# Two of six 256 KB input loads moved from the sync queue to ScalarE's queue, in a gated cross-attention block with a ternary feed-forward

## The chip, the cores and the metric

The kernel runs as one program on the 8 cores of one Trainium2 chip. Each core works on its own share of the rows, with no exchange between cores. The metric is the device time of the slowest core in microseconds (us). Engines are called PE or TensorE (matrix products), DVE or VectorE, ACT or ScalarE, POOL or GpSimd, and SP or SyncE, which only issues transfers here. A queue is a stream of transfers that one engine issues: SP has one, ScalarE has another.

## The reference, cut to what matters

```python
def reference(x, ctx_2048, g_xattn, g_ffn, w_gate, w_up, w_down):
    # x: (4, 512, 512), ctx_2048: (4, 512, 512), w_gate, w_up: (2048, 512), w_down: (512, 2048)
    x = x + tanh(g_xattn[0]) * xattn(layernorm(x), ctx_2048)
    x = x + tanh(g_ffn[0]) * ffn(layernorm(x), w_gate, w_up, w_down)
    return x

def xattn(x, weight):
    xq = quant_dequant_act_1x128(x)            # fp8 e4m3, one scale per row and 128 columns
    wq = quant_dequant_weight_128x128(weight)  # fp8 e4m3, one scale per 128 x 128 block
    return einsum('emk,enk->emn', xq, wq)

def ffn(h, w_gate, w_up, w_down):
    gate = h_bitlinear(h, w_gate)
    up = h_bitlinear(h, w_up)
    return h_bitlinear(silu(gate) * up, w_down)

def h_bitlinear(x, w):
    xq = act_quant(fwht(x))     # Hadamard transform, then 8 bits with one scale per row
    wq = weight_quant(w)        # ternary: round(w / mean|w|) clipped to -1..1
    return einsum('bsh,oh->bso', xq, wq)
```

## The kernel before, in words

Each core has 256 rows of x as two tiles of 128 x 512 (`x_sb[:, 0]` and `x_sb[:, 1]`, 256 KB each), and the context of its batch, transposed, as four blocks of 128 x 512 (`ctx_sb`, 256 KB each). The three weight matrices come as four quarters of 1 MB each (`raw`). The identity and the Hadamard matrix are 64 KB each, the gates two numbers. Every tensor stays in SBUF.

The program is written out by hand for each engine, and each engine runs its list in order; waits are semaphores, one for each load. The order of the loads is the order of their issues. SP issues both tiles of x (line 306), the four context blocks (line 308), the Hadamard matrix (line 309), then the twelve weight quarters (line 312), without a wait between them, and later stores the output (line 317). ScalarE issues the identity (line 434) and the gates (line 435) at the head of its list.

The work in the head of the kernel:

- `first_total(t)` on ScalarE (line 468) copies tile t of x to `x_c` and sums its rows; it waits for the tile's load. `first_mean(t)` on VectorE (lines 679, 680) makes the mean. `centred(t)` on ScalarE (line 473) takes it off. `first_squares(t)` (line 478) sums the squares. ScalarE's list is `first_total(0)`, `gates_limited`, `identity_narrowed`, `centred(0)`, `first_total(1)`, `first_squares(0)`, `centred(1)`, `first_squares(1)`, and so on (lines 576 to 583), after a table load and a one-column warm-up (line 575).
- `first_variance(t)` on VectorE (line 684), the inverse square root on GpSimd (line 329), then `x_step(t)` on VectorE (lines 693 to 697) make the fp8 scales of x.
- `ctx_maximum(k)` on VectorE (line 673) reads context block k when it has landed. Two blocks together are turned on TensorE (line 1082) and made into scales. VectorE's list is `first_mean(0)`, `x_maximum(0)`, `first_mean(1)`, `first_variance(0)`, `ctx_maximum(0)`, `x_step(0)`, `first_variance(1)`, `x_maximum(1)`, `x_step(1)`, `ctx_maximum(1)`, `ctx_maximum(2)`, and so on (lines 958 to 968).

After it come the fp8 rounding of x and of the context, x turned on TensorE (line 1119), the product with the context (line 1130), the second layer norm, and the feed-forward. Between these, ScalarE and VectorE sum |w| of each weight quarter (`w_abs`, lines 440 and 956; `w_abs(0, 3)` reads the first half of the gate's last quarter) and round the weights to -1, 0 and 1.

Of the kernel before, what the change touches and what calls it, by code (L numbers as in the profile page):

```python
# [46 lines left out]
def gated_cross_block(nc, x, ctx_t, gates, w_gate, w_up, w_down, hadamard, identity, out):  # L47


    T = x.shape[0]  # L50
    D = x.shape[2]
    KB = D // P
    QUARTERS, _, QW = w_gate.shape
    FF = QUARTERS * QW * P // D
    OB = FF // P
# [13 lines left out]
    with es:  # L69
        def sb(name, shape, dt=F32):  # L70
            return es.enter_context(nc.sbuf_tensor(name, shape, dt))

        def sem(name):
            return es.enter_context(nc.semaphore(name))
# [6 lines left out]
        x_sb = sb("x_sb", [P, T, D])  # L81
        x_c = sb("x_c", [P, T, D])
        stage = sb("stage", [P, T * FF])
        ctx_sb = sb("ctx_sb", [P, KB * D])
# [22 lines left out]
        def tiles(ap, n):  # L107
            return ap.rearrange("p (t n) -> p t n", t=n)
# [43 lines left out]
        x_loaded = [sem(f"x{t}_loaded") for t in range(T)]  # L152
        ctx_loaded = [sem(f"ctx{k}_loaded") for k in range(KB)]
# [27 lines left out]
        def quarter(t, m, k):  # L181
            return t[:, m, QW * k:QW * (k + 1)]
# [119 lines left out]

        @block.sync
        def _(sp):
            for t in range(T):
                sp.dma_start(x_sb[:, t, :], x[t]).then_inc(x_loaded[t], 16)
            for k in range(KB):
                sp.dma_start(tiles(ctx_sb[:, :], KB)[:, k, :], ctx_t[k]).then_inc(ctx_loaded[k], 16)
            sp.dma_start(had[:, :], hadamard).then_inc(had_loaded, 16)
            for m, w in enumerate((w_gate, w_up, w_down)):  # L310
                for k in range(QUARTERS):
                    sp.dma_start(quarter(raw, m, k), w[k]).then_inc(w_loaded[m][k], 16)
            for n, (t, first, size) in enumerate(DOWN):
                for half in range(2):
                    own = slice(first + size // 2 * half, first + size // 2 * (half + 1))
                    sp.wait_ge(final_done, 2 * n + half + 1)
                    sp.dma_start(out[:, t, own], x_sb[:, t, own]).then_inc(out_stored, 16)
            sp.wait_ge(out_stored, 2 * 16 * len(DOWN))
# [114 lines left out]
        def _(act):  # L433
            act.dma_start(ident[:, :], identity).then_inc(ident_loaded, 16)
            act.dma_start(g_in[0:1, :], gates).then_inc(g_loaded, 16)

            def w_abs(m, i):

                act.wait_ge(w_loaded[m][min(i, QUARTERS - 1)], 16)
                act.activation(share(ternary, m, i), share(raw, m, i), ACT.Abs,  # L440
                               accum_out=wpart[:, SHARES * m + i:SHARES * m + i + 1]).then_inc(summed["scalar"][m], 1)
# [913 lines left out]
```

## Time and profile before

| | us |
|---|---|
| median of 3 runs | 89.07 |
| lowest and highest of the 3 | 88.99, 92.26 |
| the profiled execution's own time | 89.12 |
| its span, first to last instruction, slowest core (core 2) | 87.3 |
| spans of the 8 cores | 85.8 to 87.3 |
| busy: PE, DVE, ACT, POOL | 65.1, 70.7, 70.3, 36.6 |

The profile shows one execution by the slowest core's clock, from its first instruction on. Time outside the span (1.8 us) is start and end of the program. A start time of a row is counted from the start of the span. A row's busy time is execution on its engine; issuing a transfer is not busy time and has the engine name with a q (SPq, ACTq). "To landing" is the time from the issue of a transfer until its semaphore is complete.

### The profile page before, as it was taken

The numbers are of one execution on the slowest core, as the hardware profiler recorded it, in microseconds if no ns is written. First come the engines' busy times: TensorE is split into PE (matmuls) and PEld (weight loads), VectorE is DVE, ScalarE is ACT, GpSimd is POOL, SyncE is SP. The second block draws the span as 40 slices with busy tenths as digits, with TensorE's granted clock in tenths as the row PEclk, the third lists the DMA queues.
The fourth block names the chain that finished last, engine by engine and source line by source line (L and its number), as shares of the span: only waits on it lengthen the run. The fifth ranks groups of instructions, "written<-read, shape, count | busy, mean of one in ns | idle before, by whom it ended". The sixth has DMA issues, their size and how long they took to land.

```text
span 87.3 us, 1161 instructions; the slowest of 8 cores (85.8 to 87.3 us)
## 1 busy us (share of the span) xinstructions
PE 65.1 (74%) x320; PEld 42.1 (48%) x324; DVE 70.7 (81%) x157; ACT 70.3 (81%) x116; POOL 36.6 (42%) x58
## 2 busy tenths in 40 slices
PE   0000046987999989978999999977699999949920
PEld 0000024973436458854446988426368887415300
DVE  1045899999962999899999999999999998999340
ACT  2888887869996999998999999996589999269300
POOL 1002799926600999998204000089079900000000
PEclk9999999999999999999999999999999999999997
DMA  2959999999999999999990000000000000000303
GB/s 21 297 150 331 319 326 338 296 345 345 356 364 315 334 315 364 364 319 349 349 323 41 0 0 0 0 0 8 0 0 0 0 0 0 0 4 0 120 18 109
DMA packets 3465, 14.89 MB, mean 171 GB/s; under 512 B 386, under 2 KB 1154, under 8 KB 1922
## 3 DMA queue, kind: packets, MB, share of 16 engines
q1 hardware_dynamic: 3312, 14.75, 51.2%
q8 instruction: 3, 0.05, 0.3%
q10 hardware_dynamic: 146, 0.07, 0.3%
q14 instruction: 4, 0.03, 0.2%
HBM read 14.29 MB, written 0.52 MB: 170 GB/s over the span
## 4 chain that ended last, share of the span: by engine, by line
PE 46%; DVE 20%; ACT 12%; issue 11%; DMA 5%; POOL 1%; DVEq 1%; SPq 0%; POOLq 0%; ACTq 0%
PE bank L1130 11%; PE bank L1235 8%; DMA x_sb<-x_dram 5%; PE bank L1101 5%; PE bank L1137 4%; PE bank L1119 4%; PE bank L1138 4%; DVE raw L858 4%; ACT stage L519 3%; ACT ternary L445 3%; PE bank L1145 2%; ACT ternary L440 2%; ACT hi L526 2%; DVE a_sb L830 2%; DVE raw L849 2%
## 5 line engine op out<-in xcount | busy, mean ns | idle before, releaser
L440 ACT ACTIVATE ternary<-raw 128x2048 bf16<-128x2048 f32 (+1 forms) x12 | 18.6, 1558 | 0.0
L1179 PE MATMUL bank<-ternary,xqT 128*128 128x512 bf16 x61 | 14.5, 379 | 0.5 <-ACT xqT L512 0.2
L445 ACT ACTIVATE ternary<-raw,cols 128x2048 int16<-128x2048 f32 (+1 forms) x8 | 12.3, 1574 | 1.1 <-DVE cols L758 1.1
L365 POOL TENSOR_SCALAR ternary<-raw,cols 128x2048 int16<-128x2048 f32 (+1 forms) x5 | 9.5, 1912 | 8.5 <-DVE cols L758 8.5
L1137 PE MATMUL bank<-had_w,hi 128*128 128x256 f32 (+1 forms) x32 | 11.1, 363 | 0.0
L370 POOL TENSOR_SCALAR ternary<-ternary 128x2048 bf16<-128x2048 int16 (+1 forms) x5 | 8.9, 1787 | 4.0 <-ACT ternary L445 3.9
L1138 PE MATMUL bank<-had_w,lo 128*128 128x256 f32 (+1 forms) x32 | 10.2, 338 | 0.0
L1130 PE MATMUL bank<-ctx_sb,stage 128*128 128x512 f32 x16 | 9.6, 758 | 0.8 <-ACT stage L449 0.8
L1082 PE MATMUL bank<-ident,cam 128*128 128x128 f32 x2 | 0.9, 463 | 11.4 <-DVE cam L673 11.4
L1179 PEld LDWEIGHTS bank<-ternary,xqT 128*128 128x128 bf16 x64 | 5.8, 99 | 6.9 <-issue 0.6
L396 POOL TENSOR_TENSOR raw<-raw 128x512 f32<-128x512 f32 x3 | 4.0, 1366 | 10.0 <-DVE raw L858 10.0
L1101 PE MATMUL bank<-ident,a_sb 128*128 128x128 f32 x40 | 6.1, 279 | 2.0 <-DVE a_sb L830 1.6
L1235 PE MATMUL bank<-ternary,raw 128*128 128x512 bf16 x31 | 7.4, 379 | 0.1
L1101 PEld LDWEIGHTS bank<-ident,a_sb 128*128 128x128 f32 x40 | 4.5, 140 | 4.3 <-DVE a_sb L830 3.2
L1137 PEld LDWEIGHTS bank<-had_w,hi 128*128 128x128 f32 x32 | 6.0, 189 | 0.9
L1138 PEld LDWEIGHTS bank<-had_w,lo 128*128 128x128 f32 x32 | 6.1, 190 | 0.6
L1130 PEld LDWEIGHTS bank<-ctx_sb,stage 128*128 128x128 f32 x16 | 3.8, 248 | 5.3 <-issue 4.3
L1082 PEld LDWEIGHTS bank<-ident,cam 128*128 128x128 f32 x2 | 0.4, 184 | 11.4 <-issue 11.3
L849 DVE TENSOR_TENSOR raw<-raw,bank 128x512 f32<-128x512 f32 x8 | 5.2, 683 | 0.7 <-PE bank L1138 0.7
L956 DVE TENSOR_REDUCE cols<-raw 128x1 f32<-128x2048 f32 (+1 forms) x3 | 5.8, 1918 | 0.0
L526 ACT ACTIVATE hi<-bank 128x512 fp32r<-128x512 f32 x8 | 4.6, 600 | 1.4 <-PE bank L1101 1.4
L837 DVE TENSOR_TENSOR lo<-bank,hi 128x512 fp32r<-128x512 f32 x8 | 5.4, 684 | 0.1
(122 smaller groups left out, 154.2 us busy)
## 6 DMA issues: line engine op xcount, KB each, us to landing
raw<-w_gate_dram SPq DMA_DIRECT2D x4, 1024.0 KB, 13.7
raw<-w_up_dram SPq DMA_DIRECT2D x4, 1024.0 KB, 23.3
raw<-w_down_dram SPq DMA_DIRECT2D x4, 1024.0 KB, 32.1
ctx_sb<-ctx_t_dram SPq DMA_DIRECT2D x4, 256.0 KB, 7.1
x_sb<-x_dram SPq DMA_DIRECT2D x2, 256.0 KB, 3.7
out_dram<-x_sb SPq DMA_DIRECT2D x4, 128.0 KB, 2.1
ident<-identity_dram ACTq DMA_DIRECT2D x1, 64.0 KB, 3.1
had<-hadamard_dram SPq DMA_DIRECT2D x1, 64.0 KB, 7.1
```

The costliest lines, as they stand in the source:

```text
L365: pool.tensor_scalar(piece(quotient, m, i), piece(raw, m, i), winv[:, m:m + 1], 0.0, ALU.mult, ALU.add).then_inc(rounded["gpsimd"][m], 1)
L370: pool.tensor_scalar(piece(ternary, m, i), piece(quotient, m, i), 1.0, -1.0, ALU.min, ALU.max).then_inc(ternary_done[m][i], 1)
L440: act.activation(share(ternary, m, i), share(raw, m, i), ACT.Abs, accum_out=wpart[:, SHARES * m + i:SHARES * m + i + 1]).then_inc(summed[" ...
L445: act.activation(piece(quotient, m, i), piece(raw, m, i), ACT.Copy, scale=winv[:, m:m + 1]).then_inc(rounded["scalar"][m], 1)
L526: act.activation(hi[:, s % AHEAD, :], ring_bank("turn", s)[:, :], ACT.Copy).then_inc(hi_done, 1)
L849: dve.tensor_tensor(both[:, 512 * half:512 * (half + 1)], even, odd, (ALU.add, ALU.subtract)[half]).then_inc(pair_done, 1)
L1101: last = pe.transpose(dst[:, P * k:P * (k + 1)], src[:, P * k:P * (k + 1)], ident[:, :])
L1130: last = pe.matmul(bank[3 + t][:, :], xT[:, t, P * k:P * (k + 1)], ctx_sb[:, D * k:D * (k + 1)], start=(k == 0), stop=(k == KB - 1))
L1137: pe.matmul(dst, hi[:, s, P * i:P * (i + 1)], had_w[:, window:window + n, :], start=first, stop=False)
L1138: return pe.matmul(dst, lo[:, s, P * i:P * (i + 1)], had_w[:, window:window + n, :], start=False, stop=last)
L1179: last = pe.matmul(dst[:, :], xqT[:, k, P * t:P * (t + 1)], ternary[:, m, at:at + D], start=(k == 0), stop=(k == KB - 1))
L1235: last = pe.matmul(y_bank("down", step)[:, 0:size], zqT[:, t, P * o:P * (o + 1)], ternary[:, 2, at:at + size], start=(o == 0), stop=(o == ...
```

## The change

Sync keeps x's first tile and the context's blocks 0, 2 and 3. x's second tile and the context's block 1 are issued by ScalarE, behind the identity and the gates and ahead of everything else on its list. Sizes, semaphores and waits stay as they were, and no other line changes.

```diff
         @block.sync
         def _(sp):
-            for t in range(T):
-                sp.dma_start(x_sb[:, t, :], x[t]).then_inc(x_loaded[t], 16)
-            for k in range(KB):
+            sp.dma_start(x_sb[:, 0, :], x[0]).then_inc(x_loaded[0], 16)
+            for k in (0, 2, 3):
                 sp.dma_start(tiles(ctx_sb[:, :], KB)[:, k, :], ctx_t[k]).then_inc(ctx_loaded[k], 16)
             sp.dma_start(had[:, :], hadamard).then_inc(had_loaded, 16)
             for m, w in enumerate((w_gate, w_up, w_down)):
@@
         def _(act):
             act.dma_start(ident[:, :], identity).then_inc(ident_loaded, 16)
             act.dma_start(g_in[0:1, :], gates).then_inc(g_loaded, 16)
+            act.dma_start(x_sb[:, 1, :], x[1]).then_inc(x_loaded[1], 16)
+            act.dma_start(tiles(ctx_sb[:, :], KB)[:, 1, :], ctx_t[1]).then_inc(ctx_loaded[1], 16)
```

ScalarE's list at its head, before (x_sb is x as loaded, x_c the centred copy, cols a tile of small columns that holds the gates and all scales):

```order
L434 DMA ident<-identity_dram 128x128
L435 DMA cols<-gates_dram 1x2
L575 ACT_TABLE_LOAD
L575 ACTIVATE cols<-cols 128x1
L468 ACTIVATE x_c,cols<-x_sb 128x512
```

and the same place now (line numbers are higher by one):

```order
L433 DMA ident<-identity_dram 128x128
L434 DMA cols<-gates_dram 1x2
L435 DMA x_sb<-x_dram 128x512
L436 DMA ctx_sb<-ctx_t_dram 128x512
L576 ACT_TABLE_LOAD
L576 ACTIVATE cols<-cols 128x1
L469 ACTIVATE x_c,cols<-x_sb 128x512
```

Two issues of 128 x 512 loads now stand ahead of the table load and of everything that ScalarE computes.

SP's list, before and now (raw is the weights, had the Hadamard matrix):

```order
-L306 DMA x_sb<-x_dram 128x512 x2
-L308 DMA ctx_sb<-ctx_t_dram 128x512 x4
-L309 DMA had<-hadamard_dram 128x128
-L312 DMA raw<-w_gate_dram 128x2048 x4
-L312 DMA raw<-w_up_dram 128x2048 x4
-L312 DMA raw<-w_down_dram 128x2048 x4
-L317 DMA out_dram<-x_sb 128x256 x4
+L305 DMA x_sb<-x_dram 128x512
+L307 DMA ctx_sb<-ctx_t_dram 128x512 x3
+L308 DMA had<-hadamard_dram 128x128
+L311 DMA raw<-w_gate_dram 128x2048 x4
+L311 DMA raw<-w_up_dram 128x2048 x4
+L311 DMA raw<-w_down_dram 128x2048 x4
+L316 DMA out_dram<-x_sb 128x256 x4
```

One load of x and one of the context are gone from it; all that stood behind them is issued one or two places earlier, in the same order.

## Rows read from the trace of the kernel before

**Rows 1.** The page's head, and the spans of the cores: span, granted TensorE clock.

```profile
span 87.3 us, 1161 instructions; the slowest of 8 cores (85.8 to 87.3 us)
...
core 1: 87.0 us, clock 0.995
```

**Rows 2.** The chain that ended last, core 2: start, length, what.

```profile
1.16 4.48 DMA x_sb<-x_dram
...
7.33 0.56 POOL cols L329
...
20.13 6.80 PE bank L1130 x10
```

**Rows 3.** The timeline of core 2, head: start, length, engine, line [idle before].

```profile
1.63 1.85 SPq L308 DMA_DIRECT2D ctx_sb<-ctx_t_dram  x4
1.74 1.28 ACT L575 ACT_TABLE_LOAD   x1 [1.74 <-issue]
...
3.62 0.63 ACT L468 ACTIVATE x_c<-x_sb 128x512 f32<-128x512 f32 x1 [0.38 <-DMA x_sb<-x_dram]
4.00 2.63 SPq L312 DMA_DIRECT2D raw<-w_gate_dram  x4
...
4.56 0.72 ACT L473 ACTIVATE x_c<-x_sb,cols 128x512 f32<-128x512 f32 x1
...
5.66 0.63 ACT L468 ACTIVATE x_c<-x_sb 128x512 f32<-128x512 f32 x1 [0.38 <-DMA x_sb<-x_dram]
...
7.77 0.69 DVE L673 TENSOR_REDUCE cam<-ctx_sb 128x4 f32<-128x512 f32 x1 [0.59 <-DMA ctx_sb<-ctx_t_dram]
...
8.37 0.22 DVE L693 TENSOR_SCALAR cols<-cols 128x4 f32<-128x4 f32 x1
...
10.55 1.26 DVE L673 TENSOR_REDUCE cam<-ctx_sb 128x4 f32<-128x512 f32 x2
```

**Rows 4.** The same timeline of core 3 (two rows), then of core 1 (three rows).

```profile
6.17 0.63 ACT L468 ACTIVATE x_c<-x_sb 128x512 f32<-128x512 f32 x1 [0.36 <-DMA x_sb<-x_dram]
...
8.52 0.23 DVE L693 TENSOR_SCALAR cols<-cols 128x4 f32<-128x4 f32 x1 [0.24 <-POOL cols L329]
...
4.65 0.63 ACT L468 ACTIVATE x_c<-x_sb 128x512 f32<-128x512 f32 x1 [1.35 <-DMA x_sb<-x_dram]
...
5.59 0.72 ACT L473 ACTIVATE x_c<-x_sb,cols 128x512 f32<-128x512 f32 x1
6.22 0.61 ACT L468 ACTIVATE x_c<-x_sb 128x512 f32<-128x512 f32 x1
```

**Rows 5.** Landing, core 2: x's two tiles; context blocks 0 and 1; identity (median).

```profile
DMA to landing us min/median/max: 2.9/3.7/4.5
...
DMA to landing us min/median/max: 6.1/6.5/7.0
...
ident<-identity_dram ACTq DMA_DIRECT2D x1, 64.0 KB, 3.1
```

**Rows 6.** Windows of core 2: engines' busy times, clock, DMA share, GB/s.

```profile
1.50:4.50 3.00, 0.00 (x0) 0.00 (x0) 0.13 (x2) 2.37 (x6) 0.00 (x0) 1.00 1.02 234
4.50:5.00 0.50, 0.00 (x0) 0.00 (x0) 0.09 (x2) 0.50 (x2) 0.00 (x0) 1.00 0.00 0
5.00:6.00 1.00, 0.00 (x0) 0.00 (x0) 0.69 (x1) 0.62 (x2) 0.00 (x0) 1.00 0.51 131
6.00:8.00 2.00, 0.00 (x0) 0.00 (x0) 0.60 (x4) 1.97 (x6) 0.56 (x1) 1.00 1.05 323
```

**Rows 7.** Gate quarters 0 and 3 (min of two), landing, and `w_abs(0, 3)`.

```profile
DMA to landing us min/median/max: 9.9/9.9/9.9
...
L312 SPq DMA_DIRECT2D raw<-w_gate_dram x1: 648/648/648, 6.0 to 6.0; - x1
...
DMA to landing us min/median/max: 17.5/18.4/19.3
...
24.19 1.04 ACT L440 ACTIVATE ternary<-raw 128x1024 bf16<-128x1024 f32 x1
```

## The prediction

> **What bounds the kernel now.** I read the spans of the cores first. They lie between 85.8 and 87.3 us [rows 1], and the metric is the longest of them. That is core 2, the profiled one, and core 1 is close behind with 87.0. Next I read the chain of waits in order of time. It starts with a transfer: x's second tile, 4.48 us from issue to landing. Then it runs through ScalarE's passes over that tile, the square root on GpSimd and the product with the context on TensorE [rows 2], and from there without a hole to the end of the kernel. So whatever is lost or won before 9 us is passed on nearly in full, unless a later load is the next to be late.
>
> The timeline of the head shows who waits [rows 3]. ScalarE issues its two small loads, loads its table from 1.74 on until 3.02 and waits 0.38 us for x's first tile. It runs `first_total(0)` at 3.62 and `centred(0)` at 4.56, waits again for the second tile, and runs `first_total(1)` at 5.66. VectorE then waits 0.59 us for the context's block 0 reads it at 7.77, and gets to `x_step(0)` (line 693) at 8.37. `ctx_maximum(1)` and `(2)` follow at 10.55. The line 693 instruction at 8.37 is my yardstick: core 2's head is late by as much as this instruction is.
>
> When nothing but x's second tile is late, the yardstick follows it at a fixed distance. Core 3 starts `first_total(1)` at 6.17, after a wait for the DMA, and reaches line 693 at 8.52 after GpSimd, a distance of 2.35 us [rows 4]. On core 2 the same distance would give 5.66 + 2.35 = 8.01; the remaining 0.36 us to 8.37 is the wait for context block 0.
>
> **The change part by part.**
>
> *The issues on ScalarE.* Two issues are added ahead of its table load. Four context loads in a row on the sync queue start from 1.63 on and take 1.85 us [rows 3], some 0.47 us each with the gap. So the table load begins at 1.74 + 0.94 = 2.68, the warm-up ends near 4.17, and `first_total(0)` starts at 4.18 instead of 3.62. `first_total(1)` starts 0.63 us behind `centred(0)` when its data is there: core 1 has 5.59 and 6.22 [rows 4]. `centred(0)` moves from 4.56 to 5.12, so `first_total(1)` can start at 5.75 at the earliest, against 5.66. This costs 0.09 us by itself on core 2. On a core whose first tile comes late anyway (core 1, 4.65) it costs nothing.
>
> *The issues on the sync queue.* Two of 19 loads leave it, so context block 0 is issued at 1.16 instead of 1.63, blocks 2 and 3 also 0.47 or 0.94 us earlier, and the Hadamard matrix and the weights 0.94 us earlier. Block 0 becomes the second load on its queue. The second load landed at 5.64 before, the third at 1.63 + 6.1 = 7.7 [rows 3, 5]. VectorE wants block 0 from about 7.2, so its wait of 0.59 us goes, worth the 0.36 us above. The weights start no sooner for it: the engines carry 323 GB/s from 6 us on [rows 6], the queue is full of data by then, and the total is unchanged. The tightest weight is the gate's last quarter: it lands at 6.0 + 17.5 = 23.5 and is read at 24.19 [rows 7], a margin of 0.7 us, so a gain of the head up to that size isn't stopped there.
>
> *x's second tile.* This is the term that decides. It is issued at 1.74 instead of 1.16, behind the identity and the gates on ScalarE's queue. The identity is 64 KB and landed 3.1 us after its issue, about when x's first tile did (the lower of the two x landings, 2.9) [rows 5]. So the two queues are served side by side, and x's second tile should get its turn when both are through. The trace shows no large load on that queue, so I bound it from both sides. By bytes: x's first tile and the identity are 328 KB (1 KB = 1000 bytes), the second tile brings it to 590, context block 0 to 852. Before, 234 GB/s for 3.0 us is 702 KB by 4.5 us, then nothing moves for half a microsecond, and 852 KB are reached at about 6.1 [rows 6]. Now block 0 and x's second tile are under way together. If the engines favour ScalarE's queue, the tile is through with 590 KB as before and lands by 5.64. If they share strictly and the hole at 4.5 us stays, it is through with 852 KB and lands where block 0 did, 7.7. Nearness doesn't settle it: in its own queue only 64 KB stand ahead of it, which speaks for the lower end, but its issue time is that of the old block 0, which speaks for the upper. I take 6.5, a little below the middle of 6.7, because a second queue may fill part of the hole.
>
> The Trainium skill, "DMA: Bandwidth & Descriptors", section "Rules for kernel authors", speaks against this change: spreading loads over SP, ACT and GpSimd gives no bandwidth, as all run on the same 16 engines; it saves issue time only. The identity landing beside the tile agrees with shared engines; the idle half microsecond is a loss of another kind than bandwidth. By the rule alone the change would be worth its issue times.
>
> *Context block 1.* It is issued at 2.2 as before (2.1) but second of the large ones on its queue, and shares with blocks 2 and 3. Before, it landed at 2.1 + 7.0 = 9.1 [rows 5]; VectorE reads it at 10.55 [rows 3]. The margin is 1.4 us, and I cost it at nothing. If it came behind a weight quarter instead, it would be late; that is a rival below.
>
> *Sum, core 2.* Yardstick: `first_total(1)` at the later of 5.75 and the landing, 6.5, plus 2.35 = 8.85, against 8.37: 0.48 us later. The other cores have the same floor and a similar landing, so I don't expect another one to be the longest by more. The profiled execution took 89.12 us (1.8 us around the span), the median of the three runs is 89.07, 0.05 less. So 89.12 + 0.48 - 0.05 = 89.55, and I say 89.5. Within 2% (1.8 us) is about what a measurement of this kernel can tell from no change.
>
> **The rivals.**
>
> *Early tile, faster.* The second queue fills the hole of 4.5 to 5.0 us [rows 6] and x's second tile lands before 5.75. ScalarE's own issues then set the pace: 5.75 + 2.35 = 8.10 against 8.37 on core 2 (-0.27) and 8.52 on core 3 (-0.42). Core 1 is bound by x's first tile at 4.65 and stays at 87.0 [rows 1, 4], so the metric gains 0.3 us: 88.8. For it speaks that engines stand idle with issued loads outstanding. Against it: in that stretch all four context blocks were already issued [rows 3], so a lack of issues isn't its cause. It decides below a landing of 6.0.
>
> *Late tile, slower.* x's second tile lands where context block 0 did, or behind it: 7.7 + 2.35 = 10.05, +1.7 us, 90.7. It decides from a landing of 6.0 on, at 1 us for each us. For it: the sharing of rings above, and the later issue. Against it: block 0's 7.7 contains the hole, and that may not come back. The skill, same page, section "Queues, rings and completion order", has each engine take turns between the queues packet by packet. By that rule tile and block finish together, which gives this rival if the hole stays and my early rival if it goes.
>
> *Late context block 1.* ScalarE's queue has to alternate with the weights, and block 1 lands after 10.3. The first weight quarter lands at 4.0 + 9.9 = 13.9 [rows 3, 7]; a block as late as that would cost 13.9 - 10.55 = 3.4 us, 92.5. Against it: x, block 1 and the identity are 590 KB on their queue, and over 1 MB stands before the weights on the other.
>
> *It does nothing that counts.* The landing is near 6.0 and the freed wait pays for it: 89.0 to 89.2. This is the lower edge of my forecast.
>
> **How the numbers follow.** Forecast (a landing of 6.0 to 7.0, 89.1 to 90.0): 0.45. Early tile (88.7 to 89.1): 0.28. Late tile (7.0 to 7.7 or a little more, 90.0 to 90.8): 0.21. Late block 1 or something unseen: 0.06. The range runs from 88.7 to 90.7: it holds the early case and all of the late one but its end. Slower by over 2% needs more than 90.85, which is the end of the late tile and block 1: 0.08. Faster by over 2% needs 87.3, which no mechanism here gives: 0.02. The rest is 0.90.
>
> **What would show it.** In the new trace: the table load at 2.7; `first_total(0)` at 4.2 on most cores; VectorE's wait for context block 0 gone; `first_total(1)` at 6.5 after a wait for the DMA of about 0.75 us; line 693 at 8.85; the hole at 4.5 us shorter but there; block 1 landed before 10. I am wrong if `first_total(1)` starts at 5.75 without a wait, if it starts after 7.2, if VectorE waits for context block 1, 2 or 3, or if the head moves and the end of the kernel doesn't follow by the same amount.

## The result and the profile after

| | before | after |
|---|---|---|
| comparable runs, us | 88.99, 89.07 | 91.55, 91.66, 91.77, 92.48 |
| median of all runs, us | 90.33 (4 runs) | 91.72 (4 runs) |
| profiled execution's own time, us | 89.12 | 92.48 |
| its span, us | 87.3 (core 2) | 90.5 (core 6) |
| spans of the 8 cores, us | 85.8 to 87.3 | 88.1 to 90.5 |

The changed kernel is slower: 1.032 times the time of before, 95% interval 1.022 to 1.042. The forecast was 89.5 us, with a range up to 90.7. Runs in which one die showed a lower clock are left out of every ratio in this document, which is why the median of all four runs of before isn't its yardstick.

The page's head and the spans of the cores (core, span, granted TensorE clock) of the changed kernel:

```profile
span 90.5 us, 1165 instructions; the slowest of 8 cores (88.1 to 90.5 us)
...
core 1: 88.1 us, clock 0.993
core 2: 88.7 us, clock 1.000
...
core 6: 90.5 us, clock 0.996
```

All cores are longer, not only one: the mean span went from 86.64 to 89.06, by 2.4 us. The clock is what it was [rows 1]. The timeline of core 6, head (start, length, engine, line, [idle before]), which answers to [rows 3]:

```profile
0.73 0.38 SPq L305 DMA_DIRECT2D x_sb<-x_dram  x1
...
1.16 1.37 SPq L307 DMA_DIRECT2D ctx_sb<-ctx_t_dram  x3
...
1.74 0.35 ACTq L435 DMA_DIRECT2D x_sb<-x_dram  x1
2.12 0.45 ACTq L436 DMA_DIRECT2D ctx_sb<-ctx_t_dram  x1
...
2.61 1.28 ACT L576 ACT_TABLE_LOAD   x1 [2.61 <-issue]
...
4.20 0.63 ACT L469 ACTIVATE x_c<-x_sb 128x512 f32<-128x512 f32 x1
...
5.14 0.72 ACT L474 ACTIVATE x_c<-x_sb,cols 128x512 f32<-128x512 f32 x1
...
9.53 0.63 ACT L469 ACTIVATE x_c<-x_sb 128x512 f32<-128x512 f32 x1 [3.66 <-DMA x_sb<-x_dram]
...
10.16 0.61 ACT L479 ACTIVATE stage<-x_c 128x512 f32<-128x512 f32 x1
...
10.96 0.68 DVE L674 TENSOR_REDUCE cam<-ctx_sb 128x4 f32<-128x512 f32 x1
...
11.88 0.23 DVE L694 TENSOR_SCALAR cols<-cols 128x4 f32<-128x4 f32 x1 [0.24 <-POOL cols L328]
...
14.07 1.27 DVE L674 TENSOR_REDUCE cam<-ctx_sb 128x4 f32<-128x512 f32 x2
```

Line 469 is `first_total`. It runs on the first tile at 4.20, and ScalarE goes on to `centred(0)` at 5.14. Then it is idle for 3.66 us until x's second tile is there, and starts on it at 9.53; on core 2 before, that was 5.66 after 0.38 us of waiting. `first_squares(0)` (10.16) needs nothing of the second tile but stands behind it in the list. So both tiles' statistics are held up. VectorE has no wait for the context any more (line 674 at 10.96), yet reaches `x_step(0)`, now line 694, at 11.88, where it was 8.37: 3.51 us later. The distance from `first_total(1)` is 11.88 - 9.53 = 2.35 us, to the hundredth what core 3 had before [rows 4].

The chain that ended last (start, length, what) shows the same, and how far it is passed on:

```profile
1.74 7.76 DMA x_sb<-x_dram
9.53 0.72 ACT x_c L469 x2
10.25 0.62 ACT stage L479 x2
11.20 0.56 POOL cols L328
...
23.67 1.19 PE bank L1131
```

The transfer is 7.76 us long instead of 4.48, and the product with the context starts at 23.67 instead of 20.13 [rows 2], 3.54 us later. The longest span grew by 3.2 us. These differences compare the worst core of before (2) with the worst core now (6). Core by core, from the step to the product the delay is passed on nearly in full (core 6: 8.00 to 11.88 at the step, 19.79 to 23.67 at the product, 3.88 us at both). The spans follow it in the mean alone: they grew by 2.4 us in the mean for a step that is 2.70 us later in the mean, but by 4.7 us on core 6, where the step lost 3.88, and by 1.4 us on core 2, where it lost 2.40. The list of waits (who waits for what, total, times, longest) has one wait for a transfer:

```profile
ACT x_c L469 <- DMA x_sb<-x_dram: 3.7, 1, 3.7
```

No engine waits for a context block or a weight, on this core or on the seven others. Landing on core 6 (in this order: context blocks 0 and 2, whose issues are at 1.16 and 1.6; block 1 and 3, at 2.1; both tiles of x):

```profile
DMA to landing us min/median/max: 3.4/5.2/7.0
...
DMA to landing us min/median/max: 8.0/8.2/8.3
...
DMA to landing us min/median/max: 3.5/5.6/7.8
```

Context block 0 has taken over the early place and landed at 1.16 + 3.4 = 4.6. Block 2 landed at 1.6 + 7.0 = 8.6 and x's second tile behind it, at 1.74 + 7.8 = 9.5. Block 1 landed at 2.12 + 8.3 = 10.4 and is read at 14.07: that would have been in time for core 2's old reading at 10.55 [rows 3], though by 0.1 us only, and late for this core's own old one at 10.18. The windows (engines' busy times, clock, DMA share, GB/s), to be laid beside [rows 6]:

```profile
1.50:4.50 3.00, 0.00 (x0) 0.00 (x0) 0.00 (x0) 1.78 (x3) 0.00 (x0) 1.00 1.06 233
4.50:5.00 0.50, 0.00 (x0) 0.00 (x0) 0.04 (x1) 0.50 (x4) 0.00 (x0) 1.00 0.16 8
5.00:6.00 1.00, 0.00 (x0) 0.00 (x0) 0.27 (x3) 0.87 (x3) 0.00 (x0) 1.00 0.65 109
6.00:8.00 2.00, 0.00 (x0) 0.00 (x0) 0.58 (x1) 0.00 (x0) 0.00 (x0) 1.00 1.08 278
```

The load stream has the shape that it had on core 2 before: 233 GB/s until 4.5, a stop, 109 GB/s (131 before), then 278 (323 before). The second queue filled no part of the stop: between 4.5 and 5.0 us the eight cores moved 0 to 131 GB/s, 24 in the mean, and 0 to 45 before, 23 in the mean. What changed in the head is which loads get through ahead of it.

The same on all eight cores, each time the start of an instruction or issue + landing in its core's trace (us; x2 is x's second tile, c0 the context's block 0, "step" line 693 or 694):

| core | 0 | 1 | 2 | 3 | 4 | 5 | 6 | 7 |
|---|---|---|---|---|---|---|---|---|
| before: x2 lands | 4.3 | 6.2 | 5.7 | 6.2 | 5.7 | 5.0 | 4.3 | 4.9 |
| before: c0 lands | 7.5 | 6.7 | 7.7 | 7.0 | 6.4 | 6.6 | 7.3 | 7.2 |
| before: step | 8.14 | 8.55 | 8.37 | 8.52 | 8.11 | 7.75 | 8.00 | 8.29 |
| after: c0 lands | 4.3 | 5.0 | 4.7 | 6.4 | 4.9 | 4.6 | 4.6 | 5.8 |
| after: x2 lands | 8.3 | 7.5 | 8.4 | 8.4 | 8.0 | 8.8 | 9.5 | 9.4 |
| after: step | 10.75 | 9.84 | 10.77 | 10.74 | 10.45 | 11.17 | 11.88 | 11.75 |

The tile and the block changed places. The step is 2.70 us later in the mean, and at the worst core 11.88 instead of 8.55. The metric follows the worst core.

### The profile page after: what moved, and what is told of

Its sections match the earlier page's. It is cut to its first block, busy times and chain, and to the rows that moved or that the text cites. A ratio compares the mean times of both kernels' runs of the same rounds, so it can differ in the third digit from the quotient of the medians.

```text
span 90.5 us, 1165 instructions; the slowest of 8 cores (88.1 to 90.5 us)
## 1 busy us (share of the span) xinstructions
PE 65.6 (72%) x324; PEld 42.1 (46%) x324; DVE 70.8 (78%) x157; ACT 70.4 (78%) x116; POOL 36.6 (40%) x58
## 4 chain that ended last, share of the span: by engine, by line
PE 44%; DVE 19%; ACT 11%; issue 10%; DMA 9%; POOL 1%; ACTq 1%; DVEq 1%; POOLq 0%
PE bank L1131 11%; DMA x_sb<-x_dram 9%; PE bank L1236 8%; PE bank L1102 5%; PE bank L1138 4%; PE bank L1120 4%; PE bank L1139 4%; DVE raw L859 4%; ACT stage L520 3%; ACT ternary L446 2%; PE bank L1146 2%; ACT ternary L441 2%; ACT hi L527 2%; DVE a_sb L831 2%; DVE raw L850 2%
## 5 line engine op out<-in xcount | busy, mean ns | idle before, releaser
L1180 PE MATMUL bank<-ternary,xqT 128*128 128x512 bf16 x64 | 15.1, 380 | 0.2
```

The costliest lines, as they stand in the source:

```text
L1180: last = pe.matmul(dst[:, :], xqT[:, k, P * t:P * (t + 1)], ternary[:, m, at:at + D], start=(k == 0), stop=(k == KB - 1))
```

## The experiments

Each kernel ran beside the kernel before on the same chip. A ratio is against it, with the 95% interval; where too few runs can be compared for an interval, the runs stand there. Line numbers differ by one or two between kernels.

### Which of the two loads, and is it the queue?

The theory: x's second tile is late because other large loads are issued ahead of it, on whatever queue. The rival: ScalarE's queue itself is served badly, or context block 1 or ScalarE's issue time costs the rest.

`e1`: the order of issues of the changed kernel, but all six large loads on the sync queue.

```diff
-            for t in range(T):
-                sp.dma_start(x_sb[:, t, :], x[t]).then_inc(x_loaded[t], 16)
-            for k in range(KB):
-                sp.dma_start(tiles(ctx_sb[:, :], KB)[:, k, :], ctx_t[k]).then_inc(ctx_loaded[k], 16)
+            sp.dma_start(x_sb[:, 0, :], x[0]).then_inc(x_loaded[0], 16)
+            sp.dma_start(tiles(ctx_sb[:, :], KB)[:, 0, :], ctx_t[0]).then_inc(ctx_loaded[0], 16)
+            sp.dma_start(tiles(ctx_sb[:, :], KB)[:, 2, :], ctx_t[2]).then_inc(ctx_loaded[2], 16)
+            sp.dma_start(x_sb[:, 1, :], x[1]).then_inc(x_loaded[1], 16)
+            sp.dma_start(tiles(ctx_sb[:, :], KB)[:, 3, :], ctx_t[3]).then_inc(ctx_loaded[3], 16)
+            sp.dma_start(tiles(ctx_sb[:, :], KB)[:, 1, :], ctx_t[1]).then_inc(ctx_loaded[1], 16)
```

> All six large loads on the sync queue, in the order in which the changed kernel issues them: x's tile 0, context 0, context 2, x's tile 1, context 3, context 1. ScalarE's list is that of before. Theory (a large load lands by its place in the order of issue over both queues, and only the first two land ahead of the idle stretch at 4.5 us): x's tile 1, now fourth, lands at 7.5 to 9 on this queue too, and the time is 2.5 to 3.5% over before. Rival (ScalarE's queue is served badly, or the turns between two queues delay it): with one queue the tile, issued at 2.1, lands by 7 on most cores, and the time is less than 1.5% over before.

One comparable run: 91.43 us beside 88.64 to 89.04 of before, some 3% longer. ScalarE's list and issues are those of before. Core 1, timeline:

```profile
8.84 0.63 ACT L470 ACTIVATE x_c<-x_sb 128x512 f32<-128x512 f32 x1 [3.19 <-DMA x_sb<-x_dram]
```

The tile landed between 8.1 and 8.8 us on the eight cores (7.5 to 9.5 in the changed kernel). So the loss is there without a second queue. It was issued at 2.1 here and at 1.74 to 1.80 in the changed kernel, so this run keeps the order and not the time of the issue.

`e2`: only context block 1 moved to ScalarE's queue, x as before (the lines by which the sync queue gives up the moved load are left out of this cut and the next).

```diff
             act.dma_start(g_in[0:1, :], gates).then_inc(g_loaded, 16)
+            act.dma_start(tiles(ctx_sb[:, :], KB)[:, 1, :], ctx_t[1]).then_inc(ctx_loaded[1], 16)
```

> Only the context's block 1 moves to ScalarE's queue; both tiles of x stay first on sync, then blocks 0, 2, 3. Theory: x's tile 1 lands at 4.3 to 6.2 as before, block 1 is in time, ScalarE's one more issue costs 0 to 0.3 us; the time is within 0.5% of before. Rival (a second large stream on ScalarE's queue hurts whatever it carries): over 1.5% slower.

89.16 and 88.95 us beside 88.64 to 89.04. The tile landed at 4.4 to 6.0. On core 1 it causes no wait:

```profile
5.71 0.61 ACT L470 ACTIVATE x_c<-x_sb 128x512 f32<-128x512 f32 x1
```

`e3`: only x's second tile moved, the context as before.

```diff
             act.dma_start(g_in[0:1, :], gates).then_inc(g_loaded, 16)
+            act.dma_start(x_sb[:, 1, :], x[1]).then_inc(x_loaded[1], 16)
```

> Only x's tile 1 moves to ScalarE's queue, behind identity and gates; sync issues tile 0, then context 0 to 3. Theory: the tile is fourth in the order of issue (1.75 us, after context 0 and 1) and lands at 7.5 to 9.5; the whole loss of the change comes back, 2.5 to 3.5% over before. Rival (the loss needs both moved loads, since they share ScalarE's queue): less than half of it.

91.49, 91.83, 91.86 and 92.14 us: ratio 1.034 (1.029 to 1.039). This is the whole loss. Core 1, timeline:

```profile
1.16 0.42 SPq L306 DMA_DIRECT2D ctx_sb<-ctx_t_dram  x1
...
1.80 0.35 ACTq L437 DMA_DIRECT2D x_sb<-x_dram  x1
...
9.24 0.63 ACT L470 ACTIVATE x_c<-x_sb 128x512 f32<-128x512 f32 x1 [3.13 <-DMA x_sb<-x_dram]
```

`e4`: the changed kernel, but the sync queue waits for x's first tile before it issues the context.

```diff
             sp.dma_start(x_sb[:, 0, :], x[0]).then_inc(x_loaded[0], 16)
+            sp.wait_ge(x_loaded[0], 16)
             for k in (0, 2, 3):
```

> The changed kernel, but sync waits for x's tile 0 to have landed before it issues the context's blocks 0, 2 and 3, so x's tile 1 is the second large load in the order of issue although it is issued on ScalarE's queue at 1.75. Theory: the tile lands at 4.3 to 6.3, like the second large load of before; context 0 lands later (8 to 9) and its wait costs about 1 us, so the time is 0 to 1.5% over before and below the changed kernel. Rival (ScalarE's queue behind its small loads is slow by itself): the tile still lands after 7.

One comparable run, 90.94 us, 2.4% above the mean of before in the same comparison (88.82). Core 2, timeline:

```profile
3.87 0.33 SPq L307 DMA_DIRECT2D ctx_sb<-ctx_t_dram  x1
...
7.16 0.63 ACT L471 ACTIVATE x_c<-x_sb 128x512 f32<-128x512 f32 x1 [1.50 <-DMA x_sb<-x_dram]
```

The tile landed at 5.9, 7.3, 7.1, 4.7, 6.9, 4.8, 6.6 and 6.7 us. The mean is 6.3, against 8.5 in the changed kernel and 5.3 before. So some 2.3 us of the 3.2 us that the tile lost came from the large loads ahead of it, and about 1 us stayed. Only on three cores was it as early as the old place gave. Being second in the order of issues isn't all: it was still issued at 1.75 and not at 1.16, and context block 1 stood right behind it. Which of the two the rest belongs to is not shown. This half of my theory missed, and so did the time, 2.4% for an expected 0 to 1.5%. The time isn't the tile's alone: where the tile was early, VectorE waited for context block 0 instead, 2.3 and 2.2 us on cores 3 and 5. On core 1, the longest with 89.0 us, the tile came at 7.3 and the block later still:

```profile
9.99 0.69 DVE L676 TENSOR_REDUCE cam<-ctx_sb 128x4 f32<-128x512 f32 x1 [1.12 <-DMA ctx_sb<-ctx_t_dram]
```

### What is the stop at 4.5 us, and can the tile be put ahead of it?

`h1`: x as one load of 512 KB. `h4`: x as four loads of 128 KB. `h2`: every first issue held back by some 0.6 us. `h3`: x's second tile first on ScalarE's queue, where the identity was, and the identity on the sync queue.

The edit of `h1`, then of `h4` (in `h1` both `first_total` wait for the one load, in `h4` each waits for its two; these lines are left out):

```diff
-            for t in range(T):
-                sp.dma_start(x_sb[:, t, :], x[t]).then_inc(x_loaded[t], 16)
+            sp.dma_start(x_sb[:, :, :], x.rearrange("t p d -> p t d")).then_inc(x_loaded[0], 16)
```

```diff
             for t in range(T):
-                sp.dma_start(x_sb[:, t, :], x[t]).then_inc(x_loaded[t], 16)
+                for h in range(2):
+                    sp.dma_start(x_sb[:, t, 256 * h:256 * (h + 1)], x[t][:, 256 * h:256 * (h + 1)]).then_inc(x_loaded[t], 16)
```

of `h2` (the semaphore is that of two small fills on VectorE), then of `h3`:

```diff
+            sp.wait_ge(ones_made, 2)
             for t in range(T):
...
+            act.wait_ge(ones_made, 2)
             act.dma_start(ident[:, :], identity).then_inc(ident_loaded, 16)
```

```diff
             sp.dma_start(x_sb[:, 0, :], x[0]).then_inc(x_loaded[0], 16)
+            sp.dma_start(ident[:, :], identity).then_inc(ident_loaded, 16)
...
-            act.dma_start(ident[:, :], identity).then_inc(ident_loaded, 16)
+            act.dma_start(x_sb[:, 1, :], x[1]).then_inc(x_loaded[1], 16)
             act.dma_start(g_in[0:1, :], gates).then_inc(g_loaded, 16)
```

> The kernel before, but both tiles of x come in one load of 512 KB, so one load fewer stands ahead of the context. What cuts the large loads in two at 4.5 us? If it is a count of loads (the third or fourth waits), context 0 now lands ahead of the stretch, by 6 on most cores. If it is the bytes moved (600 to 700 KB) or the time, context 0 lands after 6.4 as before. Tile 0 is ready only with tile 1 (4.3 to 6.2), so the time is 0.5 to 2% over before either way.

> The kernel before, but both queues wait for VectorE's two memsets (some 0.6 us) before their first issue. If the stretch of 4.5 to 5.0 us is bound to the program's clock, it stays there with fewer bytes ahead of it (some 450 KB), and x's tile 1 lands after 6.5 on most cores (time 1.5 to 3% over before). If it is bound to bytes or loads, everything moves by 0.6 us: the stretch to 5.1 to 5.6, and the time 0.5 to 0.8% over before.

> x's tile 1 is ScalarE's first issue (0.7 us, beside tile 0 on sync), the identity goes to sync behind tile 0, the context stays on sync. ScalarE has no more issues than before. Theory (place in the order of issue decides): both tiles are among the first two, land by 5 and nearly together, and the identity by 5.5; ScalarE's first_total(1) doesn't wait; the time is from 0.5% under to 0.5% over before, 2.5 to 3.5% under the changed kernel. Rival (a large load on ScalarE's queue is slow as such): tile 1 lands after 7 and the time is over 2% above before.

> The kernel before, but each tile of x comes in two loads of 128 KB (256 columns each), so two loads more stand ahead of the context. If a count of loads cuts the stream, the second half of tile 1 is behind the stretch and ScalarE starts first_total(1) after 7 on most cores. If bytes or time cut it, tile 1 lands at 4.3 to 6.5 as before, a little later for the two more issues of some 0.45 us.

| kernel | ratio | x2 lands | c0 lands |
|---|---|---|---|
| h1 | 1.022 (1.007 to 1.036) | 4.6 to 8.3 (as part of x) | 5.7 to 9.4 |
| h2 | 1.006 (1.001 to 1.012) | 5.0 to 6.2 | 7.0 to 7.8 |
| h3 | 1.010 (1.004 to 1.017) | 4.1 to 5.5, the first tile 3.8 to 5.3 | 6.3 to 8.8 |
| h4 | one run, 89.63 us | 5.9 to 7.5 | 6.9 to 9.6 |

The windows of `h2`, core 0 (columns as above):

```profile
2.00:4.50 2.50, 0.00 (x0) 0.00 (x0) 0.00 (x0) 1.49 (x2) 0.00 (x0) 1.00 0.59 218
4.50:5.00 0.50, 0.00 (x0) 0.00 (x0) 0.00 (x0) 0.06 (x1) 0.00 (x0) 1.00 1.62 205
5.00:5.50 0.50, 0.00 (x0) 0.00 (x0) 0.00 (x0) 0.50 (x2) 0.00 (x0) 1.00 0.00 0
```

of `h4`, core 0:

```profile
1.50:4.00 2.50, 0.00 (x0) 0.00 (x0) 0.00 (x0) 1.70 (x3) 0.00 (x0) 1.00 0.69 181
4.00:4.50 0.50, 0.00 (x0) 0.00 (x0) 0.00 (x0) 0.50 (x3) 0.00 (x0) 1.00 0.23 6
```

and of `h1`, core 3:

```profile
2.00:4.50 2.50, 0.00 (x0) 0.00 (x0) 0.00 (x0) 1.30 (x2) 0.00 (x0) 1.00 0.82 289
4.50:5.00 0.50, 0.00 (x0) 0.00 (x0) 0.00 (x0) 0.22 (x1) 0.00 (x0) 1.00 1.53 258
5.00:5.50 0.50, 0.00 (x0) 0.00 (x0) 0.00 (x0) 0.50 (x3) 0.00 (x0) 1.00 0.24 74
```

then core 1 of the same execution:

```profile
1.50:4.00 2.50, 0.00 (x0) 0.00 (x0) 0.00 (x0) 1.49 (x2) 0.00 (x0) 1.00 0.72 109
4.00:4.50 0.50, 0.00 (x0) 0.00 (x0) 0.00 (x0) 0.00 (x0) 0.00 (x0) 1.00 0.28 45
```

In `h2` the stop came half a microsecond later on this core, with the issues. On seven of its eight cores the stretch from 4.0 to 4.5 us still moved 200 to 418 GB/s, where it moved 12 to 205 before; core 2 had 16 there. So the stop isn't tied to a moment of the program, though single cores differ. Nor is it tied to an amount of data. In `h4` it came after 2.5 x 181 = 452 KB, before after 3.0 x 234 = 702 KB [rows 6], in `h1` the stream first sank after 2.5 x 289 + 0.5 x 258 = 852 KB on core 3 and after 2.5 x 109 = 272 KB on core 1.

A number of loads doesn't explain it either. With one load fewer (`h1`), block 0 landed at 5.7 to 6.2 on four cores and at 7.8 to 9.4 on the other four. With two loads more (`h4`), ScalarE started `first_total(1)` after 7 us on two cores and not on most. What the stop is stays open.

`h3` shows the tile on ScalarE's queue and early, at 4.1 to 5.5 us. So that queue is no obstacle. It costs 1% all the same, more than the half percent that I had allowed. Two cores are the longest, with 88.2 us each. On core 5 the first tile landed at 5.3 and ScalarE waited 2.1 us for it. On core 1 VectorE waited for context block 0:

```profile
8.87 0.69 DVE L673 TENSOR_REDUCE cam<-ctx_sb 128x4 f32<-128x512 f32 x1 [1.68 <-DMA ctx_sb<-ctx_t_dram]
```

### If the small loads are in the way

The theory here was that the identity and the gates hold one of the early places, and that the split would pay if they were issued later. Both are on the sync queue behind the first context block in `i2`, `i3` and `i4`, and `gates_limited` and `identity_narrowed` stand behind `first_squares(1)` in ScalarE's list. `i1` moves the gates alone, and `gates_limited` to the end.

The order of the issues on the two queues:

| kernel | sync queue | ScalarE's queue |
|---|---|---|
| i1 | x's tiles, context 0 to 3, Hadamard, gates | identity |
| i2 | x's tiles, context 0, identity, gates, context 1 to 3 | none |
| i3 | x's first tile, context 0, identity, gates, context 1 to 3 | x's second tile |
| i4 | x's first tile, context 0, identity, gates, context 2, 3 | x's second tile, context 1 |

and ScalarE's list in `i2` to `i4`:

```diff
             first_total(0)
-            gates_limited()
-            identity_narrowed()
             centred(0)
             first_total(1)
             first_squares(0)
             centred(1)
             first_squares(1)
+            gates_limited()
+            identity_narrowed()
```

> The kernel before with the gates' load (8 bytes) moved from ScalarE's second issue to the end of the small loads on sync, and the one instruction that reads it moved behind first_squares(1). Reading so far: the stream stops after a certain number of loads, counted over both queues, not after a number of bytes. If so, one load fewer ahead of the context lets context 0 through ahead of the stop: it lands by 6 instead of 6.4 to 7.7, and VectorE never waits for it; time 0 to 0.6% under before. If each queue has its own count, sync's third load (context 0) stays behind the stop, after 6.4, and the time is within 0.3% of before.

> The kernel before with identity and gates issued on sync behind x and context 0, and their two readers on ScalarE moved behind first_squares(1). ScalarE issues nothing. If the count runs over both queues: x's tiles and context 0 (and the identity) all land ahead of the stop, x's tile 1 by 4.5 on most cores, context 0 by 5.5; ScalarE starts first_total(1) without a wait; time 0.5 to 1.2% under before. If the count is per queue: tile 1 as before or a little earlier for the 64 KB less (4.2 to 6), context 0 after 6.4; time 0 to 0.5% under before.

> As the one before, but x's tile 1 is ScalarE's only issue, at 0.7 us beside tile 0 on sync. If place in the order of issue is all that counts, both tiles land nearly together at 4 to 4.5 (tile 0 later by up to 0.7 us than alone), and the time is 0.3 to 1% under before. If ScalarE's queue were slow by itself, tile 1 would land after 6.

> The changed kernel's own split (x's tile 1 and context 1 on ScalarE's queue, the other four large loads on sync), with identity and gates issued on sync behind context 0 and their readers on ScalarE moved behind first_squares(1), so that tile 1 is ScalarE's first issue. If the changed kernel lost its 3% because tile 1 stood fourth among the large loads behind two small ones, the whole loss goes: tile 1 lands by 5, time from 1% under to 0.3% over before. If the split over two queues costs by itself, 1.5% or more over before remains.

| kernel | ratio | x2 lands |
|---|---|---|
| i1 | 0.996 (0.990 to 1.002) | 4.6 to 6.3 |
| i2 | 0.997 (0.988 to 1.006) | 4.2 to 5.0 |
| i3, split | 1.018 (1.004 to 1.032) | 6.7 4.2 6.4 4.4 4.3 6.7 6.5 4.9 |
| i4, split | 1.019 (1.009 to 1.029) | 5.6 6.2 4.4 6.7 6.6 4.2 6.6 4.3 |

`i2` did what it should in the head: core 1 has the second tile without a wait, and line 695, `x_step(0)`, at 7.47 instead of 8.55 [rows 4].

```profile
5.14 0.61 ACT L470 ACTIVATE x_c<-x_sb 128x512 f32<-128x512 f32 x1
...
7.47 0.23 DVE L695 TENSOR_SCALAR cols<-cols 128x4 f32<-128x4 f32 x1 [0.24 <-POOL cols L333]
```

But the end doesn't show it within what can be measured. Block 0 landed at 5.9 to 6.9 us and not by 5.5, and in `i1`, with the load of the gates out of its way, at 6.5 to 9.2, no earlier than before: neither bears out a count of loads over both queues. No version here is measurably faster than the kernel before.

`i3` and `i4` missed what I expected of them. With the tiles first on their queues and nothing small ahead, both are late on four cores of `i3` and five of `i4`, and 1.8 and 1.9% of loss remain. `i3`, core 0, timeline, then the landing of both tiles:

```profile
0.72 0.40 ACTq L437 DMA_DIRECT2D x_sb<-x_dram  x1
...
0.73 0.38 SPq L305 DMA_DIRECT2D x_sb<-x_dram  x1
...
6.52 0.63 ACT L470 ACTIVATE x_c<-x_sb 128x512 f32<-128x512 f32 x1 [3.87 <-DMA x_sb<-x_dram]
...
DMA to landing us min/median/max: 5.8/5.9/6.0
```

This is now `first_total(0)`, 3.87 us of idle time before it. The two tiles are issued within 0.01 us of each other, on two queues, and land within 0.2 us of each other. On one queue the first comes ahead of the second (3.5 and 4.3, 4.6 and 6.2, 3.6 and 5.7 on cores 0 to 2 of the kernel before) and `first_total(0)` can begin.

The two queues alone don't make the tiles late, though. In `h3` the tiles have the same two issues at 0.73, and both landed by 5.5 on every core. There the identity is second on the sync queue and context block 0 is issued at 1.63; in `i3` and `i4` it is issued at 1.17. This is a rival that the landings of all kernels allow. Where a third 256 KB of large loads had been asked for by 1.22 us (`h1`, on one queue; `i3`, `i4`, and `j1` and `j2` below), some or all of them were late. Where only two had been asked for by then (before, after, `e1` to `e3`, `h3`, `i1`, `i2`), both landed by 6.4 us. No run tested this by itself.

### Turns between the queues, or a quota of each queue?

What was left: each queue may get two loads through before the stop, or the queues may be served in turns, so that loads under way together finish together. `j1` issues x's second tile as the second load of ScalarE's queue, at the same time as context block 0 on the sync queue. By the quota it lands before the stop, by turns both land together, behind it. The context stays on the sync queue. `j2` is the changed kernel, with context block 1 on ScalarE's queue, and the gates behind the tile. Both have:

```diff
             act.dma_start(ident[:, :], identity).then_inc(ident_loaded, 16)
+            act.dma_start(x_sb[:, 1, :], x[1]).then_inc(x_loaded[1], 16)
             act.dma_start(g_in[0:1, :], gates).then_inc(g_loaded, 16)
```

> As e3_x1_only, with one swap: x's tile 1 is ScalarE's second load (1.2 us, behind the identity), the gates its third. If each queue gets two loads through ahead of the stop, tile 1 and context 0 both pass: tile 1 lands by 5.5 on most cores, and the time is 1% or less over before, against 3.4% in e3. If the count runs over both queues, tile 1 competes with context 0 for the second large place: one of the two is after 6.4 on each core, and the time is 1 to 3% over before.

> The changed kernel with the same swap and nothing else: x's tile 1 ahead of the gates on ScalarE's queue, context 1 last. Per queue: most of the 3.2% goes, 0 to 1.2% over before remains (two more issues on ScalarE). Over both queues: 1.5 to 3% remains.

Ratios 1.028 (1.023 to 1.033) and 1.026 (1.010 to 1.041). `j1`, core 0, timeline, then the landing of x's second tile and of context block 0:

```profile
1.15 0.42 SPq L306 DMA_DIRECT2D ctx_sb<-ctx_t_dram  x1
1.16 0.45 ACTq L436 DMA_DIRECT2D x_sb<-x_dram  x1
...
7.05 0.63 ACT L470 ACTIVATE x_c<-x_sb 128x512 f32<-128x512 f32 x1 [0.59 <-DMA x_sb<-x_dram]
...
DMA to landing us min/median/max: 5.9/5.9/5.9
...
DMA to landing us min/median/max: 5.7/5.7/5.7
```

They landed at 7.1 and 6.8 us. On all eight cores the tile came 0.2 to 0.6 us behind the block, at 7.0 to 8.8, where issued at 1.16 on the sync queue, with no other large load at the same moment, it landed at 4.3 to 6.2. The quota is refuted. On the worst core (5) the tile landed at 8.8, and that core's span of 89.7 us is the longest. So even with its old issue time the tile loses once the block is issued beside it. Whether that is the turns of the two queues, or three large loads asked for by 1.2 us, these runs don't separate: the block, second on the sync queue, was late as well, at 6.6 to 8.5 against 4.3 to 6.4 in the changed kernel.

The ratios of `j1` and `j2` hold a second cost, which I had not reckoned with. The gates now stand behind the tile in the queue, and `gates_limited` stands ahead of `centred(0)` in ScalarE's list. From the list of waits of `j1`, core 3:

```profile
ACT cols L569 <- DMA cols<-gates_dram: 1.6, 1, 1.6
```

The tile landed at 7.4 there and `first_total(1)` started at 8.46. On five cores of `j1` that wait, of 1.3 to 2.5 us, and not the tile set the start, by 0.2 to 1.1 us. The landings are not touched by it, and neither is the start on core 5.

The Trainium skill, "DMA: Bandwidth & Descriptors", section "Queues, rings and completion order", has each DMA engine go round between the queues that have work, a packet from each; `j1` and `i3` agree, with 0.2 to 0.6 us between loads that were issued together. So does `j2` on seven cores (0.2 to 0.8 us), but not on core 4, where block and tile were both issued at 1.16 and landed at 6.0 and 8.1. The rule in its section "Rules for kernel authors", that spreading over issuing engines gives no bandwidth, agrees as well: 233 GB/s to 4.5 us after, 234 before. What these runs add as a cost is that the tile is no longer the earlier of the two: in each of these pairs the load of the sync queue landed first.

## Why the prediction was wrong

**The step that failed is "x's second tile".** I bounded its landing by 5.64 and 7.7 us and took 6.5. It landed at 7.5 to 9.5, 8.5 in the mean and 9.5 on the core that sets the metric. Put into my own sum, 9.5 + 2.35 = 11.85, against 11.88 measured; and 89.12 + 11.85 - 8.37 = 92.60 us, against 92.48 of the profiled execution. That this comes out to a tenth is in part luck, as it puts the landing of core 6 on the base of core 2. On core 2 itself the tile landed at 8.4 and the step came at 10.77, 2.40 us later, which by my sum makes 91.5 us.

**A second step failed with it: "I don't expect another one to be the longest by more."** The landings spread over 2 us, and core 6, the shortest before with 85.8 us, had the latest one: its step came 1.11 us behind core 2's, and its span is 1.8 us longer. So of the 3.5 us between 8.37 and 11.88, 2.4 are the lateness that core 2 has as well, and 1.1 the worst core's own.

The upper bound was wrong in its counting. It gave the tile the bytes of x's first tile, the identity, itself and context block 0, and the old landing of block 0. But block 2 moved up to an issue at 1.6, ahead of the tile's 1.74, and it landed ahead of the tile on every core: the tile was the fourth of the large loads and not the third. `e1` has just that order on a single queue and shows the same lateness, 8.1 to 8.8. `e3`, with block 1 in that place, shows it too. `e4` takes the two blocks away and gets 2.3 us of the landing back. I had read in the rows that the context's issues move 0.47 us forward, and used it only for VectorE's wait.

**The late tile rival** had the right mechanism, the tile behind block 0 with the stop in between, at the price of 1.7 us for "7.7 or a little more". The measured price is 3.2 us of span. With it, slower by over 2% would have been the result of this rival altogether; I gave that 0.08.

**"A second queue may fill part of the hole"** and the early tile rival: refuted. 8 GB/s in the stop after, 0 before.

**The issues on ScalarE:** right. Table load at 2.61 (2.68 forecast), `first_total(0)` between 4.01 and 4.20 on seven cores (4.18), `centred(0)` at 5.14 (5.12). The 0.09 us that they cost are hidden behind the late tile.

**The wait for context block 0** is gone, as forecast, with block 0 at 4.3 to 6.4. But it was worth 0.36 us on core 2 and took the place that was worth ten times that on the worst core. Both wanted the same early place in the stream; the diff hands it from the load that is wanted at 5.3 to the one that is wanted at 7.2.

**Context block 1:** costs nothing that can be measured, as forecast; `e2` shows it by itself in two runs, 0.3% over the mean of before. It landed at 9.6 to 10.5 and not "before 10" on every core. Some of the old readings, at 9.9 to 10.7 on the eight cores, would have waited for it; the new ones, at 12.0 to 14.1, had it with room. **The weights** make nobody wait, as forecast.

**The yardstick** was right: 2.35 us from `first_total(1)` to the step on all eight cores, and from the step to the product nearly in full on every core. To the end it holds in the mean of the cores (2.70 us at the step, 2.4 in the span) and not on each: 3.88 and 4.7 us on core 6, 2.40 and 1.4 on core 2. What makes that difference stays open. That the other direction is passed on as well is not shown: in `i2` the step came at 7.46 to 7.81 us on the cores, some 0.6 us earlier than before, and 0.997 (0.988 to 1.006) allows for both.

**What would have led to the right time:** to list the large loads by issue time after the change (0.73, 1.16, 1.63, 1.74) and give them the landings of the old first to fourth: the tile then gets the place of the old block 1, 9.1 us by [rows 5], and 9.1 + 2.35 = 11.45. That is 3.1 us over 8.37, which makes 92.2 us; measured were 91.55 to 92.48. This is said with the result known, and `e4` shows that the place in the order is most of the landing and not all of it.

## What to carry to other kernels

Where several large loads open a kernel, look first at the order of their issue times over all queues together, and not at the place on a queue: a load on a second queue behind two small ones was the fourth large one, and the whole kernel ended 3% later. Write down the landings by place before, lay the new order on them, and look at who loses a place, not only at whose wait goes. Two loads issued on two queues at once landed close together in most cases here, so the urgent one is safer alone at the head. The list of the engine that reads it should not hold other ready work behind it.

## What was not expected of the hardware

- Loads that are issued together on two queues finished close together, with one exception: 0.2 us apart in `i3`, 0.2 to 0.6 in `j1`, 5.7 to 6.0 us after their issue on core 0, 0.2 to 0.8 in `j2` but 2.1 on its core 4. On one queue the same pair came one after the other on the cores of the kernel before.
- The load stream stops for about half a microsecond after its first loads, with more loads outstanding: 8 and 0 GB/s in a window of 0.5 us. It follows the issues on most cores (`h2`), isn't tied to bytes (452 KB in `h4`, 702 before, 852 and 272 on two cores of `h1`), and an 8-byte load less doesn't shift it visibly (`i1`, block 0 still at 6.5 to 9.2). Its cause stays open.
- With 512 KB asked for at the very start (`h1`, `i3`, `i4`), about half of the cores had it at 4.2 to 5.0 us and the others at 5.6 to 8.3, in the same execution. In `h3`, with the next large load asked for at 1.63 and not at 1.16 to 1.22, all eight had it by 5.5. What divides the cores is open.
- An issue of a 256 KB load took ScalarE 0.35 and 0.45 us, 0.87 with the gaps, and the table load stood behind it.
